# Time step times input on GpSimd for batches 1 to 3, own PSUM banks for the first front, attention scores in PSUM, one-hots from transposed indices, and a new schedule

### What does this kernel compute?

```python
def _L0_attn_ref(hidden_states, W_in, conv_w, conv_b, W_x, W_dt, dt_bias, A, D, W_out):
    ...
    xz = jnp.einsum('bld,ed->bel', hidden_states, W_in)
    x, z = jnp.split(xz, 2, axis=1)
    x = quant(x, SCALE_X)
    xp = jnp.pad(x, ((0, 0), (0, 0), (D_CONV - 1, 0)))
    xc = jax.lax.conv_general_dilated(xp, conv_w[:, None, :], (1,), 'VALID', dimension_numbers=('NCH', 'OIH', 'NCH'), feature_group_count=D_INNER)
    u = quant(jax.nn.silu(xc + conv_b[None, :, None]), SCALE_CONV_OUT)
    x_dbl = jnp.einsum('bdl,ed->ble', u, W_x)
    dt_in, B, C = jnp.split(x_dbl, [DT_RANK, DT_RANK + D_STATE], axis=-1)
    dt = jax.nn.softplus(jnp.einsum('blr,dr->bld', dt_in, W_dt) + dt_bias)
    ...
    def step(h, inp):
        dt_t, u_t, B_t, C_t = inp
        dA = jnp.exp(dt_t[..., None] * A)
        h = dA * h + (dt_t * u_t)[..., None] * B_t[:, None, :]
        return (h, jnp.einsum('bdn,bn->bd', h, C_t))
    _, ys = jax.lax.scan(step, h0, xs)
    y = ys.transpose(1, 2, 0) + D[:, None] * u
    y = y * jax.nn.silu(z)
    y = fwht(y.transpose(0, 2, 1))
    return jnp.einsum('ble,de->bld', y, W_out)

def _L0_xattn_ref(q, k, attn_mask, key_padding_mask, qc_score, Wq, bq, Wk, bk):
    ...
    scores = jnp.einsum('bsh,bth->bst', qp, kp) * scaling
    scores = scores * qc_score
    mask = attn_mask[None, :, :] | key_padding_mask[:, None, :]
    scores = jnp.where(mask, -jnp.inf, scores)
    return jax.nn.softmax(scores, axis=-1)

def _L0_ffn_ref(x, gate_w, w1, w3, w2, a1, b1, a3, b3, a2, b2):
    ...
    logits = xf @ gate_w.T
    top_w, top_i = jax.lax.top_k(logits, TOP_K)
    routing = jax.nn.softmax(top_w, axis=-1)
    ...
    def expert_step(acc, p):
        A1, B1, A3, B3, A2, B2, we = p
        h1 = base1 + xf @ A1.T @ B1.T * LORA_SCALE
        h3 = base3 + xf @ A3.T @ B3.T * LORA_SCALE
        act = jax.nn.silu(h1) * h3
        out = act @ w2.T + act @ A2.T @ B2.T * LORA_SCALE
        return (acc + we[:, None] * out, None)
...
x = x + _L0_attn_ref(_layernorm(x, axis=-1), ...)
x = x + _L0_xattn_ref(ctx_512, ctx_512, mask_SxS2_bk1, mask_BxS2_bf0, _layernorm(x, axis=-1), ...)
x = x + _L0_ffn_ref(_layernorm(x, axis=-1), ...)
```

### What was edited?

- The product dtu = dt x u of batches 1 to 3 is formed on GpSimd; batch 0 keeps it on VectorE. The factor QS x QS goes into B, by a per-partition scale.
- For batch 0 each stage of the front has a bank of its own. The tanh of the SiLU, the second half's log of the softplus (both halves' in batch 0), and the attention scores stay in PSUM.
- C is projected in the same matmuls as B and turned, in place of 24 matmuls of its own.
- The expert indices are turned as 128-wide copies and compared with a column of ranks while being copied out of PSUM; before, one-hots were made first and turned. The routing denominator is formed on ScalarE.
- Thirteen matmuls on zeros open TensorE's program.
- CARRY goes from 12 to 16 beats, the masks are set up in four pieces, and the schedules of all fronts and rests are new.

The diff; of the schedules only those of the set-up and of front 0 are shown.

```diff
-DECAY, INPUT, LOAD_B, CARRY, TURN, WEIGH = -8, -12, -56, 12, 44, 52
+DECAY, INPUT, LOAD_B, CARRY, TURN, WEIGH = -8, -12, -56, 16, 44, 52
...
+WAKE = 13
...
 AT = {
-    "act.split_wx": (0,), "act.split_wx_rest": (1,), "dve.setup_wx_low": (2,), "dve.setup_weights": (0,),
-    "dve.setup_masks": (2,), "pool.hadamard4": (0,), "pe.hadamard_out": (1,), "act.hadamard_out": (2,),
-    "dve.setup_conv": (0,), "dve.setup_wx": (0,),
+    "pe.rank_turn": (412,), "act.rank_copy": (416,), "act.split_wx": (0,), "act.split_wx_rest": (1,),
+    "dve.setup_wx_low": (2,), "dve.setup_weights": (0,), "dve.setup_masks": (5, 5, 5, 5), "pool.hadamard4": (0,),
+    "pe.hadamard_out": (2,), "act.hadamard_out": (8,), "dve.setup_conv": (0,), "dve.setup_wx": (1,),
 }

 AT_F0 = {
-    "pe.f_proj_x": (480, 481), "pe.f_turn": (480,), "pe.f_conv": (482, 482), "pe.f_proj_z": (480, 483),
-    "pe.f_xproj": (483, 483), "pe.f_cproj": (483,), "pe.f_dtproj": (483, 483), "act.f_norm": (480,),
-    "act.f_xn_copy": (481,), "act.f_xcopy": (482, 483), "act.f_q": (482, 483), "act.f_tap": (482, 482, 483, 483),
-    "act.f_vtanh": (483, 484), "act.f_ztanh": (484, 486), "act.f_u": (483, 485), "act.f_split": (486,),
-    "act.f_ccopy": (486,), "act.f_abs": (486, 487), "act.f_exp": (486, 487), "act.f_softplus": (487,),
-    "dve.f_clip": (482, 483), "dve.f_conv": (483, 484), "dve.f_silu": (483, 484), "dve.f_uclip": (483, 484),
-    "dve.f_gate": (484, 484), "dve.f_dt": (484, 484), "dve.f_dtu": (484, 485), "pool.f_rstd": (480,),
+    "pe.f_proj_x": (480, 480), "pe.f_turn": (480,), "pe.f_conv": (481, 481), "pe.f_proj_z": (480, 481),
+    "pe.f_xproj": (482, 482), "pe.f_cturn": (484,), "pe.f_dtproj": (483, 484), "act.f_norm": (480,),
+    "act.f_xn_copy": (480,), "act.f_xcopy": (481, 483), "act.f_q": (481, 484), "act.f_tap": (482, 482, 485, 485),
+    "act.f_vtanh": (484, 487), "act.f_ztanh": (483, 487), "act.f_u": (486, 488), "act.f_split": (488,),
+    "act.f_ccopy": (490,), "act.f_abs": (489, 489), "act.f_exp": (489, 489), "act.f_softplus": (490,),
+    "dve.f_clip": (481, 482), "dve.f_conv": (483, 485), "dve.f_silu": (484, 485), "dve.f_uclip": (484, 485),
+    "dve.f_gate": (483, 485), "dve.f_dt": (486, 486), "dve.f_dtu": (486, 486), "pool.f_rstd": (480,),
     "dve.f_stats": (480,), "sp.x_load": (580,), "sp.b_store": (692,),
 }
...
-        w_x3 = [sb(f"w_x3_{i}", [P, CT, WX], BF16) for i in range(3)]
+        w_x3 = [sb(f"w_x3_{i}", [P, CT, P + 2 * NS], BF16) for i in range(3)]
...
-        b_t = sb("b_t", [NS, T])
+        bc_t = sb("bc_t", [2 * NS, T])
...
-        sc = sb("sc", [P, TT, T])
...
-        hot = sb("hot", [P, 2, TT, P], BF16)
+        rank_col = sb("rank_col", [P, 1])
+        blank = sb("blank", [P, 512], BF16)
+        two = sb("two", [P, 1])
+        b_scale = sb("b_scale", [2 * NS, 1])
...
+        WIDE = ((slice(0, P + NS), slice(0, P + NS)), (slice(P + NS, P + 2 * NS), slice(2 * P, 2 * P + NS)))
...
+        head = {"turn": (f_ps,), "x": (r_ps, ffn_ps[0]), "z": (f_ps, ffn_ps[1]), "conv": (ffn_ps[1], h_t[0]),
+                "xproj": (h_t[1],), "cturn": (h_t[0],), "dt": (r_ps, ffn_ps[0])}
+        def front_bank(b, stage, i=0):
+            if b == 0:
+                return head[stage][i]
+            return r_ps if stage == "z" else f_ps
...
         def pair(bank, i=None):
...
+        def log1p(b, i):
+            return pair(front_bank(b, "dt", i)) if b == 0 or i else dt_abs[:, 0:2, :]
...
+            def wake():
+                pe.wait_ge(s["blank_set"], 1)
+                for _ in range(WAKE):
+                    mm(h_t[1][:, :], blank[:, 0:P], blank[:, :], start=True, stop=True)
...
             def f_turn(b):
...
-                take(f_ps, ("f_xn_t", b + 1))
+                bank = front_bank(b, "turn")
+                take(bank, ("f_xn_t", b + 1))
...
-                        last = turn(pair(f_ps, k)[:, a * P:a * P + P], x_t[:, a, k * P:k * P + P], ident[:, :])
+                        last = turn(pair(bank, k)[:, a * P:a * P + P], x_t[:, a, k * P:k * P + P], ident[:, :])
...
             def f_proj_x(b, i):
-                take(f_ps, ("f_clip", 2 * b + i + 1))
-                project(f_ps, b, i).then_inc(s["f_projx"], 1)
+                bank = front_bank(b, "x", i)
+                take(bank, ("f_clip", 2 * b + i + 1))
+                project(bank, b, i).then_inc(s["f_projx"], 1)
             def f_conv(b, i):
...
-                take(f_ps, ("f_conv", 2 * b + i + 1))
+                bank = front_bank(b, "conv", i)
+                take(bank, ("f_silu", 2 * b + i + 1))
...
-                            last = mm(pair(f_ps, j), conv_d[:, c, part, tap, :], q[:, c, tap:tap + T],
+                            last = mm(pair(bank, j), conv_d[:, c, part, tap, :], q[:, c, tap:tap + T],
...
             def f_proj_z(b, i):
-                bank = r_ps
+                bank = front_bank(b, "z", i)
...
+                bank = front_bank(b, "xproj")
...
-                    take(f_ps, ("f_dtin", b + 1), ("f_b", b + 1))
-                n, m = 0, NS if j else P
+                    take(bank, ("f_dtin", b + 1), ("f_b", b + 1))
+                n, m = 0, 2 * NS if j else P
...
-                        last = mm(pair(f_ps, j)[0:m, :], part[:, k, j * P:j * P + m], u_t[b % 2][:, k, :],
+                        last = mm(pair(bank, j)[0:m, :], part[:, k, j * P:j * P + m], u_t[b % 2][:, k, :],
...
-            def f_cproj(b):
-                pe.wait_ge(s["wx_lo"], 1)
-                pe.wait_ge(s["f_u"], 2 * b + 2)
-                take(f_ps, ("f_c", b + 1))
+            def f_cturn(b):
+                pe.wait_ge(s["f_b"], b + 1)
+                bank = front_bank(b, "cturn")
+                take(bank, ("f_c", b + 1))
...
-                    n = 0
-                    for k in range(CT):
-                        for part in w_x3:
-                            last = mm(f_ps[:, a * NS:a * NS + NS], u_t[b % 2][:, k, a * P:a * P + P],
-                                      part[:, k, 2 * P:2 * P + NS], start=(n == 0), stop=(n == 3 * CT - 1))
-                            n += 1
-                last.then_inc(s["f_cproj"], 1)
+                    last = turn(bank[:, a * 2 * NS:(a + 1) * 2 * NS], bc_t[:, a * P:a * P + P],
+                                ident[0:2 * NS, 0:2 * NS])
+                last.then_inc(s["f_cturned"], 1)
             def f_dtproj(b, i):
...
-                take(f_ps, ("f_pos", 2 * b + i + 1))
+                bank = front_bank(b, "dt", i)
+                take(bank, ("f_dt" if b == 0 or i else "f_pos", 2 * b + i + 1))
...
-                    last = mm(pair(f_ps, j), w_dt[:, c * P:c * P + P], dt_in[:, :], start=True, stop=True)
+                    last = mm(pair(bank, j), w_dt[:, c * P:c * P + P], dt_in[:, :], start=True, stop=True)
...
-                take(r_ps, ("a_gated", u + 1))
+                take(r_ps, ("a_x2", u + 1))
...
+            def rank_turn():
+                pe.wait_ge(s["ld_ffn"], 16)
+                take(f_ps, ("rank_col", 1))
+                turn(f_ps[:, 0:P], rank_expert[:, :], ident[:, :]).then_inc(s["rank_turned"], 1)
             def g_turn_hot(u):
...
-                pe.wait_ge(s["g_hot"], u + 1)
+                pe.wait_ge(s["g_topf"], u + 1)
...
-                hb = f_ps[:, 0:256].bitcast(BF16).rearrange("p (s t) -> p s t", s=2)
...
-                        last = turn(hb[:, i, a * P:a * P + P], hot[:, i, a, :], identb[:, :])
+                        last = turn(pair(f_ps, i)[:, a * P:a * P + P],
+                                    topf[:, a, i:i + 1].to_broadcast([P, P]), ident[:, :])
...
+            wake()
...
-                go(xn_t[:, :, :], pair(f_ps), ACT.Copy).then_inc(s["f_xn_t"], 1)
+                go(xn_t[:, :, :], pair(front_bank(b, "turn")), ACT.Copy).then_inc(s["f_xn_t"], 1)
...
             def f_ztanh(b, i):
...
-                act.wait_ge(s["f_silu"], 2 * b + 2)
-                go(th[:, 2 * i:2 * i + 2, :], pair(r_ps), ACT.Tanh, scale=0.5).then_inc(s["f_ztanh"], 1)
+                act.wait_ge(s["f_quant"], 2 * b + i + 1)
+                go(th[:, 2 * i:2 * i + 2, :], pair(front_bank(b, "z", i)), ACT.Tanh, scale=0.5).then_inc(s["f_ztanh"], 1)
...
             def f_vtanh(b, i):
...
-                if b:
-                    act.wait_ge(s["f_z"], 2 * b)
-                go(th[:, 2 * i:2 * i + 2, :], v[:, 2 * i:2 * i + 2, :], ACT.Tanh, scale=QS).then_inc(s["f_vtanh"], 1)
+                go(pair(front_bank(b, "conv", i)), v[:, 2 * i:2 * i + 2, :], ACT.Tanh, scale=QS).then_inc(s["f_vtanh"], 1)
...
-                go(b_t[:, :], pair(f_ps, 1)[0:NS, :], ACT.Copy).then_inc(s["f_b"], 1)
-                go(dt_in[:, :], pair(f_ps, 0), ACT.Copy, scale=QS).then_inc(s["f_dtin"], 1)
+                    act.wait_ge(s["f_cturned"], b)
+                bank = front_bank(b, "xproj")
+                act.wait_ge(s["pads_set"], 1)
+                go(bc_t[:, :], pair(bank, 1)[0:2 * NS, :], ACT.Copy, scale=b_scale[:, 0:1]).then_inc(s["f_b"], 1)
```

(140 more changed lines are left out.)

180 lines of the change are left out of this document (88 added, 92 removed).

### What does the profiler show before the change?

The page is one execution under the profiler, slowest core; times in us unless marked ns, Lnnn a source line. Parts: engine busy times, 40 slices in busy tenths (PEclk is TensorE's granted clock), DMA queues, the critical chain, the costliest instruction groups (busy, mean ns, idle before and its releaser), DMA issues. The chain is left out here.

```text
span 431.9 us, 6830 instructions
## 1 busy us (share of the span) xinstructions
PE 344.1 (80%) x1924; PEld 271.4 (63%) x1924; DVE 357.5 (83%) x593; ACT 254.9 (59%) x647; POOL 285.2 (66%) x360
## 2 busy tenths in 40 slices
PE   1857566595785975789989998696979899999987
PEld 0644344373564754568777667475757788787885
DVE  7830299999999999899999999999999997665421
ACT  2461897558795557947865685387574873214231
POOL 1800097477568286629999674489999999626654
PEclk9996588589597795699999999799999999999999
DMA  7920101020200210000000210100100000000000
GB/s 274 367 90 12 64 31 44 24 73 4 74 26 0 68 57 26 24 26 24 27 26 2 74 26 25 49 26 26 50 26 14 13 25 2 0 22 3 3 12 14
DMA packets 12501, 19.14 MB, mean 44 GB/s; under 512 B 1072, under 2 KB 8688, under 8 KB 12208
## 3 DMA queue, kind: packets, MB, share of 16 engines
q1 hardware_dynamic: 12464, 18.71, 13.2%
HBM read 17.59 MB, written 1.11 MB: 43 GB/s over the span
## 5 line engine op out<-in xcount | busy, mean ns | idle before, releaser
L1179 POOL TENSOR_TENSOR bu<-b_rep,dtu 128x512 f32<-128x512 f32 x128 | 164.5, 1294 | 92.6 <-DVE h L1424 44.5
L984 ACT ACTIVATE decay<-dt,small 128x255 f32<-128x255 f32 (+1 forms) x320 | 122.8, 424 | 67.1 <-DVE h L1424 66.7
L1424 DVE TENSOR_TENSOR_SCAN h<-decay,bu 128x512 f32<-128x512 f32 x128 | 154.7, 1211 | 1.8 <-ACT decay L984 0.8
L629 PE MATMUL h_t<-small,h 128*128 128x128 f32 x512 | 85.1, 299 | 35.1 <-DVE acc L1435 34.0
L629 PEld LDWEIGHTS h_t<-small,h 128*128 128x128 f32 x512 | 64.4, 153 | 56.3 <-DVE h L1424 27.8
L1435 DVE SCALAR_TENSOR_TENSOR acc<-h_t,c_t,acc 128x512 f32<-128x512 f32 x120 | 87.5, 729 | 0.2
L738 PE MATMUL work<-xf_t,ffn 128*128 128x256 f32 (+1 forms) x240 | 50.1, 354 | 2.4 <-DVE x L1586 1.5
L738 PEld LDWEIGHTS work<-xf_t,ffn 128*128 128x128 f32 x240 | 39.9, 199 | 8.0 <-issue 4.0
L1213 POOL TENSOR_TENSOR aw<-hg,h 128x256 f32<-128x256 f32 (+1 forms) x60 | 37.3, 625 | 10.0 <-DVE hg L1568 7.7
L560 PE MATMUL work<-xn_t,w_in 128*128 128x256 f32 x128 | 36.0, 435 | 9.8 <-ACT xn_t L880 3.3
L1067 ACT ACTIVATE ht<-work 128x256 f32<-128x256 f32 (+1 forms) x60 | 20.1, 334 | 37.1 <-PE work L752 36.9
(11 more groups left out here) (140 smaller groups left out, 505.6 us busy)
## 6 DMA issues: line engine op xcount, KB each, us to landing
b_rep<-b_rows SPq DMA_DIRECT2D x32, 256.0 KB, 3.4
ffn<-in_ffn SPq DMA_DIRECT2D x1, 3912.0 KB, 15.3
x_t<-in_x SPq DMA_DIRECT2D x4, 256.0 KB, 3.4
w_in<-in_w_in SPq DMA_DIRECT2D x1, 1024.0 KB, 6.6
x_res<-in_x SPq DMA_DIRECT2D x4, 256.0 KB, 3.3
out<-x SPq DMA_DIRECT2D x3, 256.0 KB, 2.1
h<-in_w_x SPq DMA_DIRECT2D x1, 544.0 KB, 7.4
aw<-in_w_out SPq DMA_DIRECT2D x1, 512.0 KB, 8.4
```

Source lines behind the costliest of these rows:

```text
L629: last = turn(h_t[k % 2][:, c * P:c * P + P], h[:, (4 * g + c) % HRING, m * P:m * P + P], ident[:, :])
L984: last = go(bank[:, j, 1:], dt[b % 2][:, c, cols][:, 1:], ACT.Exp, scale=a_log[:, c, n + j:n + j + 1])
L1179: made = tt(into, blocks_of(b_rep[:, g % BRING, :], blocks), dtu[b % 2][:, c:c + 1, cols].to_broadcast([P, blocks, cols.stop - cols.start] ...
L1424: ve.tensor_tensor_scan(h[:, k % HRING, :], decay[k % 2][:, :], bu[:, k % 3, :], 0.0, ALU.mult, ALU.add).then_inc(s["scanned"], 1)
```

### How fast was the old version?

| what | value |
|---|---|
| time, median of 3 runs | 435.57 us (433.95 to 436.37) |
| the profiled execution | 433.68 us, span of its trace 431.9 us |
| busy: TensorE, VectorE, ScalarE, GpSimd | 344.1, 357.5, 254.9, 285.2 us |
| scans, 128 on VectorE | 154.7 us, 54.8 to about 361 us |
| one-hots on VectorE (hot), 16 | 4.5 us |
| routing denominators on VectorE (g_one), 5 | about 2 us |
| scan inputs bu on GpSimd, 128 | 164.5 us |
| granted TensorE clock, mean | 0.905; 0.73 of full speed between 40 and 60 us |

### What was expected?

The prediction took a dependent chain before the first scan, then VectorE, then TensorE from 340 us, to bound the kernel. From 435.6 us it took 14 for the head and 7 for the middle: about 414 us, range 405 to 424.

### What happened to the run time?

Faster: a run takes 4.0% less time than it did.

The changed kernel takes 417.09 us, the median of four runs (415.33 to 419.95), beside 434.78 us for the kernel before; the ratio is 0.9595 (95% interval 0.9525 to 0.9666). It is 17.7 us faster, inside the range of the forecast and 3 us above its value.

What follows compares the result with a forecast made beforehand.

Steps and rivals of the forecast that it cites:

- The head's sum of 14 us: Ahead of the first scan: own banks, merged C projection and filler matmuls were to save an estimated 14 us.
- some 8 us between clips and convolutions: In the head: with its own banks the second clip need not wait for work queued between; some 8 us.
- 4 at the B and C projection: In the head: the projection for B and C no longer stands behind the gates' projections; 4 us.
- 3 at the halves of the time step: In the head: the time step's second projection need not wait for ScalarE to empty the shared bank; 3 us.
- the filler 1 or 2: In the head: matmuls on zeros keep the clock up, adding 1 or 2 us.
- The middle's 7 us: After the head, where VectorE bounds: 7 of the 12 us taken off VectorE were credited to the time.
- the 12 of the forecast: VectorE's lighter work: products 5 us, SiLU 2.4, attention sum 2.3, one-hots and routing weights about 3; 12 us.
- The SiLU and the attention sum fell as was said: On VectorE: one operand in PSUM cuts SiLU from 0.963 to 0.667 us, attention sum from 0.762 to about 0.47.
- the deduction of 5 us: Late in the kernel TensorE is nearly full, so only 7 of VectorE's 12 us were credited.
- The way to the slower side: Head saves nothing, TensorE swallows the 12 us, GpSimd's products delay scans by 8 us: 443 us; slower had chance 0.03.
- the price of an operand in SBUF: On VectorE: moving an operand to PSUM was priced from the gate, 0.667 against 0.963 us for the SiLU, eight times.

### Why the forecast held, and where it was off

**What bounds the kernel.** The forecast had a chain ahead of the first scan, then VectorE, then TensorE, and all three are in the traces. Banks of its own for the first front, put alone into the kernel before, moved the first scan from 54.8 to 46.0 us, and the time fell by the same 8.8 us (434.96 to 426.18): what the head loses, the end loses. The six products alone, moved to GpSimd, saved 5.3 us by the medians (434.96 to 429.69; 3.3 to 8.8 by the interval), no less than the 4.8 us that they had cost VectorE. Late in the kernel TensorE is the fullest engine, after the change as before (39.05 of 40 us busy between 340 and 380 us, 58.1 of the 64.6 us behind the last scan).

**The main cause.** The head is 14.0 us shorter (first scan at 40.8 us for 54.8), of 17.7 us in all. Two things make it, and they overlap. The banks as the only change brought the first scan 8.8 us forward. Everything but the banks (the changed kernel with its first front in two shared banks again; only the turned B and C kept a bank of their own) brought it 9.3 us forward, to 45.5 us, and that kernel took 422.3 us, 5.2 more than the changed one. So the banks are worth 8.8 us in the old order and 4.7 us in the new one, and neither part can be called the larger. Of the rest the filler matmuls gave 0.9 us (without them the first scan came at 41.7 us, and the time was the same, 417.28 for 417.09 us). How what is left divides between the new order and the C projection that was merged into B's is not shown. A few set-up pieces moved alone, with the old banks, brought the time step 4.4 us forward and the end not at all, since the masks then stood 4.6 us long ahead of the first scan.

**The head's sum of 14 us.** Its size came out to a tenth, its terms did not, and that is partly luck. The forecast gave the banks some 8 us between clips and convolutions, 4 at the B and C projection, 3 at the halves of the time step, and the filler 1 or 2; these add up to 16 or 17, and it came down to 14 without a term for it. With the banks alone the clips hardly moved (15.3 and 20.6 us for 15.4 and 21.0): the second clip had been waiting for VectorE's four mask operations, 3.56 us, queued before it. The trace of the kernel before showed that, as the clip starts at 20.98 us without any wait, on the heels of the masks that began at 17.50. The banks alone paid later: 3.5 us by the earlier start of the B and C projection, 1.9 us as it ran in 2.88 us for 4.81, and 3.4 us between it and the time step, where the C projection and the second half no longer waited for ScalarE. The 1.9 us are the clock's: the granted clock was 0.61 of full speed between 35 and 40 us before, and 1.00 under the projection with the banks alone; it was 1.00, and the projection took 2.88 us, also with the old banks and a few set-up pieces moved. The 6 us at the clips are real (15.11 for 20.98 us), but belong to the order: with the shared banks in the new order the second clip came at 14.5 us. The filler brought 0.9 us in the head, none in the median.

**The middle's 7 us.** This term was too large. The median fell by 17.7 us and the head by 14.0, so all that follows the first scan gave 3.7 us. VectorE did become lighter by 9.8 us in all (357.5 to 347.7), for the 12 of the forecast. The SiLU and the attention sum fell as was said (on average 0.963 to 0.672 us and 0.762 to 0.481), but the comparison that replaced the one-hots still took 3.2 us for their 4.5, and the time step's eight sums took 1.6 us more than before (see below). Between the first and the last scan, in the kernel without the filler, VectorE was busy 4.7 us less than before (295.2 for 299.9 us) and idle 6.2 us more (12.6 for 6.4), so the phase was 1.5 us longer (307.8 for 306.3). In the profiled execution of the changed kernel, the slowest of four, it was idle 17.2 us. Part of what VectorE saved there was filled by pieces of unit 3 (of the rest of batch 3's first half) that came in from the tail: its busy time in the tail fell from 32.26 to 27.41 us, by an estimate from its groups of instructions 3.7 us by pieces moved and 1.2 by cheaper ones. That only moves time; the tail shrank from 70.9 to 64.6 us. The waits that grew most, in the changed kernel, are for the turned states from TensorE, 4.0 us, and for the decays from ScalarE, 3.9 us; before, the first isn't in the list, which goes down to 0.2, and the second is 0.8:

```profile
DVE acc L1487 <- PE h_t L652: 4.0, 4, 2.0
DVE h L1476 <- ACT decay L1021: 3.9, 5, 1.0
DVE hg L1625 <- ACT h L1105: 2.0, 2, 1.5
```

(engine, tile and line, releaser; us in total, times, longest.) So the step that failed is the deduction of 5 us: the forecast let only TensorE, near the end, hold back what VectorE saves, but of the 9.8 us that VectorE saved some 6 are not in the time, for the most part by waits elsewhere. VectorE's idle time grew at three places: in the 39 us after the first scan 4.6 us for 0.6, between 140 and 160 us 3.0 for 0.2 (154 to 174 before), and from 280 us to the last scan 6.2 for 2.1 (from 294 before). In the changed kernel giving VectorE 6.6 us of work back cost 3.7 us by the medians, and the last scan ended 3.9 us later than without the filler, so VectorE still bounds the phase, but only in part.

What makes it wait stays open. TensorE's amount of work wasn't shown to be the brake: with 120 of its matmuls left out under the scans, the time fell by 3.1 us, within the scatter. Its clock may be part of it. The profiled executions with and without the filler had 0.88 and 0.91 of full speed granted in the scan phase, 259.7 and 251.0 us of TensorE busy for the same matmuls, and 17.2 and 12.6 us of VectorE idle; but before the change 0.89 went with 6.4 us of idle, and no run kept the clock fixed. Nor were the old schedules of the later fronts and rests tried in the changed kernel, so which pieces of the new ones cause the waits isn't known either.

**The way to the slower side.** The forecast's strongest way to a slower kernel was that the products on GpSimd, 8 us (6.9 as measured), would hold up the scans' inputs (its sum, 435.6 and 8, is 443.6 and not 443). The products ran on GpSimd between 73 and 254 us. The two waits of the scans for GpSimd in the changed kernel lie outside of that, 1.1 us ahead of the first scan and 1.2 us behind 312 us, and the products alone gained their full price, so nothing of the 8 us appeared.

**Why the price of an operand in SBUF.** The forecast took the price of two operands in SBUF from means (SiLU 0.963 us, with one operand in PSUM 0.672). The mean hides two prices. The same SiLU took 0.70 us in the middle and 1.43 at the most in the kernel before, and the time step's sum, both operands in SBUF, 0.682 and 1.431. The short ones began while GpSimd was idle or within 0.2 us of the end of its instruction, the long ones while it worked. In the changed kernel the three sums of that kind took 1.27 to 1.73 us, and each ended 0.54 to 0.56 us after the GpSimd instruction in which it had begun. With the logarithm in PSUM the sum took 0.68 us, also the one that began under a GpSimd instruction (at 179.78 us). In the Trainium skill, the page SBUF — State Buffer, section Who interferes with whom, says that a VectorE instruction with two SBUF inputs contends with GpSimd instructions that read SBUF, and one with at most one such input doesn't; these rows agree. So an operand in PSUM saves nothing on the operation itself but the wait for GpSimd, which is busy 240 of 313 us of the scan phase, and what it saves depends on where the schedule puts the operation.

### What carries over to other kernels?

Time ahead of the first step of a phase that is bound by one engine is worth its full length, so follow that chain before trimming the phase; but ask of each late start whether a buffer or the queue of the engine itself held it, since a start without a wait in the trace means the queue. A piece that is moved out of a chain must land where its engine is idle: the masks cost nothing beside the projection and all that they take ahead of the first scan. Two changes to one chain can overlap, so take each away from the new kernel as well as putting it alone into the old one: the banks were 8.8 us one way and 4.7 the other. While an engine had almost no idle time, what was taken from it counted in full; once its waits for others grow from one version to the next, book the idle time against the savings before adding them up.

### What was not expected of the hardware?

VectorE's sum of two 128x512 operands in SBUF has two prices, 0.67 to 0.69 us when GpSimd is idle as it begins, and 1.27 to 1.73 us when it begins under a GpSimd instruction. With one operand in PSUM it has one, 0.676 to 0.692 us. The first line is the kernel before, the others the changed kernel (shortest, middle, longest in ns):

```profile
L1405 DVE TENSOR_TENSOR dt<-v,dt_abs x8: 668/682/1431, 51.1 to 263.3; 128x512 f32<-128x512 f32 x8
```

```profile
L1457 DVE TENSOR_TENSOR dt<-work,v x5: 676/677/692, 36.7 to 251.5; 128x512 f32<-128x512 f32 x5
L1457 DVE TENSOR_TENSOR dt<-dt_abs,v x3: 1272/1423/1728, 71.8 to 250.2; 128x512 f32<-128x512 f32 x3
```

One of the three, and the GpSimd instruction that it began under, which ended at 72.57 us:

```profile
71.29 1.28 POOL L1214 TENSOR_TENSOR bu<-b_rep,dtu 128x512 f32<-128x512 f32 x1 [1.58 <-DVE h L1476]
71.84 1.27 DVE L1457 TENSOR_TENSOR dt<-dt_abs,v 128x512 f32<-128x512 f32 x1
```

It works the other way too: in the kernel before a sum that began at 177.87 us, with GpSimd idle, took 0.67 us, and the GpSimd instruction that began 0.25 us later took 1.54 us for its usual 1.27.

And the clock went with how closely TensorE's work was packed: between 25 and 30 us TensorE was busy 2.65 of 5 us in the old head, 4.46 with the banks alone and 5.00 in the changed head, and the 24 matmuls for B, C and the time step, behind that stretch or in it, took 4.81, 2.88 and 2.88 us, at a granted clock of 0.61, 1.00 and 1.00 of full speed. Thirteen matmuls of filler at the start made no difference to them.
